# Self edges read from the diagonal, nine gathers and one direct row load, a scan in quarters, a wider prefold

## The edit

The self edges come from the diagonal of the matrix, read once by a strided transfer in stage one, and are taken out of the scan: by a mask after the prefold, or by a negated diagonal added on TensorE. The list of a row has 17 entries, the self edge first; its row is loaded by an ordinary transfer, the other nine dense entries and the spare one are gathered. The scan finds the leaders of four quarters and works on those 32; the prefold covers 2560 columns, so TensorE folds 11 blocks. The completeness sums move to one comparison behind the loop, ScalarE's sum is split in two, the order of the work on VectorE and TensorE in a pass is new, and there are two exceptional groups. In full indentation less two levels:

```diff
...
-K = 16
+K = 17
...
-PAIRS = 2
...
-SCAN = 5
-DECODE = 6
+SCAN = 6
...
-EXC = 3
+SUM_AT = 5120
+EXC = 2
...
+QUARTERS = 4
+QW = FW // QUARTERS
+SPAN = 512
+PRE_BLOCKS = 5
+APART = 5
...
+diagonal = t["adj"].rearrange("a b -> (a b)")[0:(N - 1) * (N + 1) + 1:N + 1].rearrange("(t p) -> p t", p=P).unsqueeze(2)
...
+            sp.dma_start(code[:, :, 0:1], diagonal, allow_slow_non_contiguous=True).then_inc(consts_in, 16)
...
-    rest = sb("rest", [P, FW], c=c2)
-    code = sb("code", [P, 2, K], c=c2)
+    minus = sb("minus", [P, 2, P], c=c2)
+    leaders = sb("leaders", [P, 2, 8 * QUARTERS], c=c2)
+    value = sb("value", [P, NT, K], U32, c=c2)
...
+    column = sb("column", [P, 3, K], U32, c=c2)
...
+    def is_merged(tile):
+        return tile * P // SPAN % (2 * APART) < PRE_BLOCKS
...
+                def load_self(tile):
+                    n = tile % NEARS
+                    wait(sp, summed, (tile - NEARS) * NG + 1)
+                    sp.dma_start(near[:, n * SLOTS, :], node_table[tile * P:(tile + 1) * P, :]).then_inc(self_in[n], 16)
...
+                    if 1 <= i <= NT:
+                        load_self(i - 1)
...
+                DIRECT = [b for b in range(2 * FOLDS) if not (b < PRE_BLOCKS or 0 <= b - 2 * APART < PRE_BLOCKS)]
+                PARTS = len(DIRECT) + PRE_BLOCKS
+
+                def order(tile):
+                    own = tile * P // SPAN
+                    return sorted([(b, False) for b in DIRECT], key=lambda x: x[0] != own) + [(b, True) for b in range(PRE_BLOCKS)]
+
                 def fold(tile, parts):
-                    u = tile % 2
+                    u, blocks = tile % 2, order(tile)
                     for n in parts:
-                        j, side = divmod(n, 2)
-                        at = slice(side * 512, (side + 1) * 512)
+                        block, merged = blocks[n]
+                        side = block % 2
                         if n == 0:
                             pe.wait_ge(adj_in[u], (tile // 2 + 1) * 16)
-                            wait(pe, scanned, (tile - 2) * SCAN + 3)
-                        if j < FOLDS - 2 * PAIRS:
-                            g, src = j + PAIRS, adj[:, u, (j + PAIRS) * FW + side * 512:(j + PAIRS) * FW + (side + 1) * 512]
-                        else:
-                            if n == 2 * (FOLDS - 2 * PAIRS):
-                                pe.wait_ge(prefolded, tile + 1)
-                            h = j - (FOLDS - 2 * PAIRS)
-                            g, src = FOLDS - PAIRS + h, half[:, u, h * FW + side * 512:h * FW + (side + 1) * 512]
-                        mm = pe.matmul(p_f[u][:, at], fold_diag[:, g * P:(g + 1) * P], src,
-                                       start=j == 0, stop=j == FOLDS - PAIRS - 1)
+                            wait(pe, scanned, (tile - 1) * SCAN)
+                        if n == len(DIRECT):
+                            pe.wait_ge(prefolded, tile + 1)
+                        g = block // 2 + (APART if merged else 0)
+                        src = half[:, u, :] if merged else adj[:, u, :]
+                        same = [m for m in range(PARTS) if blocks[m][0] % 2 == side]
+                        mm = pe.matmul(p_f[u][:, side * SPAN:(side + 1) * SPAN], fold_diag[:, g * P:(g + 1) * P],
+                                       src[:, block * SPAN:(block + 1) * SPAN], start=n == same[0], stop=n == same[-1])
+                        if n == 0 and not is_merged(tile):
+                            pe.wait_ge(negated, unmerged(tile) + 1)
+                            at = tile * P % FW
+                            mm = pe.matmul(p_f[u][:, at:at + P], fold_diag[:, g * P:(g + 1) * P], minus[:, u, :],
+                                           start=False, stop=False)
...
+                pe.wait_ge(consts_in, 16 * len(consts) + 16)
                 fold(0, range(PARTS))
                 for i in range(NT + 3):
                     folds = i + 1 < NT
+                    if i >= 3:
+                        add_up(i - 3)
                     if folds:
                         fold(i + 1, range(0, 2))
-                    if 0 <= i - 2 < NT:
-                        bring_back(i - 2)
-                    if i >= 3:
-                        add_up(i - 3)
                     if i < NT:
                         find_offsets(i)
                     if folds:
-                        fold(i + 1, range(2, 5))
+                        fold(i + 1, range(2, 4))
+                    if 0 <= i - 2 < NT:
+                        bring_back(i - 2)
+                    if folds:
+                        fold(i + 1, range(4, 5))
                     if i < NT:
                         send_columns(i)
                     if folds:
-                        fold(i + 1, range(5, 8))
+                        fold(i + 1, range(5, PARTS - 2))
                     if 0 <= i - 2 < NT:
                         give_weights(i - 2)
                     if folds:
-                        fold(i + 1, range(8, PARTS))
+                        fold(i + 1, range(PARTS - 2, PARTS))
...
+                def sum_edges(tile, part):
+                    at = (slice(0, SUM_AT), slice(SUM_AT, N))[part]
+                    act.wait_ge(counted, 3 * tile + 1)
+                    nc.scalar.activation(seen[:, at], adj[:, tile % 2, at], ACT.Abs,
+                                         accum_out=totals[:, part, tile:tile + 1]).then_inc(counted, 1)
...
                 for i in range(NT + 2):
                     if i + 1 < NT:
                         count_edges(i + 1)
+                        sum_edges(i + 1, 0)
                     if i >= 2:
                         exponentials(i - 2)
                     if i + 1 < NT:
-                        sum_edges(i + 1)
+                        sum_edges(i + 1, 1)
...
-                        for k in range(k0, k1):
+                        for k in range(max(k0, 1), k1):
...
+                dve.wait_ge(consts_in, 16 * len(consts) + 16)
...
+                def scan_row(tile):
+                    u, at = tile % 2, tile * SCAN
+                    first, second = code[:, tile, 1:9], code[:, tile, 9:17]
+                    dve.wait_ge(folded, tile + 1)
+                    for c in range(QUARTERS):
+                        ins = v.max(leaders[:, 0, 8 * c:8 * c + 8], p_f[u][:, c * QW:(c + 1) * QW])
+                    ins.then_inc(scanned, 1)
+                    dve.wait_ge(scanned, at + 1)
+                    v.max(first, leaders[:, 0, :]).then_inc(scanned, 1)
+                    dve.wait_ge(scanned, at + 2)
+                    v.match_replace(leaders[:, 1, :], first, leaders[:, 0, :], 0.0).then_inc(scanned, 1)
+                    v.max_index(place[:, u, 1:9], first, p_f[u][:]).then_inc(scanned, 1)
+                    dve.wait_ge(scanned, at + 3)
+                    v.max(second, leaders[:, 1, :]).then_inc(scanned, 1)
+                    dve.wait_ge(scanned, at + 5)
+                    v.max_index(place[:, u, 9:17], second, p_f[u][:]).then_inc(scanned, 1)
 
                 def prefold(tile):
                     u = tile % 2
                     dve.wait_ge(adj_in[u], (tile // 2 + 1) * 16)
                     wait(dve, folded, tile - 1)
-                    v.scalar_tensor_tensor(half[:, u, :], adj[:, u, 0:PAIRS * FW], 2.0 ** (16 * (FOLDS - PAIRS)),
-                                           adj[:, u, (FOLDS - PAIRS) * FW:N], ALU.mult, ALU.max).then_inc(prefolded, 1)
+                    width, far = PRE_BLOCKS * SPAN, APART * FW
+                    ins = v.scalar_tensor_tensor(half[:, u, :], adj[:, u, 0:width], 2.0 ** (16 * APART),
+                                                 adj[:, u, far:far + width], ALU.mult, ALU.max)
+                    if not is_merged(tile):
+                        ins.then_inc(prefolded, 1)
+                        return
+                    ins.then_inc(merged_raw, 1)
+                    at = tile * P % (APART * FW)
+                    dve.wait_ge(merged_raw, tile + 1 - unmerged(tile))
+                    v.tensor_tensor(half[:, u, at:at + P], half[:, u, at:at + P], apart[:], ALU.mult).then_inc(prefolded, 1)
+
+                def negate_self(tile):
+                    if is_merged(tile):
+                        return
+                    wait(dve, folded, tile - 1)
+                    v.tensor_scalar(minus[:, tile % 2, :], ident[:], code[:, tile, 0:1], -1.0, ALU.mult, ALU.mult).then_inc(negated, 1)
 
...
-                    dve.wait_ge(scanned, tile * SCAN + 4)
-                    v.scalar_tensor_tensor(spare_seen[:], code[:, tile % 2, DENSE:K], 0.0, spare_one[:], ALU.is_gt, ALU.mult,
...
-                        v.scalar_tensor_tensor(gone[:], code[:, u, :], 0.0, absent[:], ALU.is_equal, ALU.mult,
-                                               accum_out=missing[:, T]).then_inc(decoded, 1)
+                        v.tensor_scalar(gone[:], code[:, tile, :], 0.0, -BIG, ALU.is_le, ALU.mult).then_inc(decoded, 1)
...
```

(115 more changed lines are left out.)

50 lines of the change are left out of this document (12 added, 38 removed).

## The computation

```python
_a = jax.random.bernoulli(jax.random.fold_in(_gk, 2), 0.000488281, (8192, 8192))
_a = jnp.logical_or(_a, jnp.swapaxes(_a, -1, -2))
_a = jnp.logical_or(_a, jnp.eye(8192, dtype=bool))
adj = _a * jax.random.uniform(key3, (8192, 8192), jnp.float32, 0.05, 1)
...
def _L0_gnn_ref(x, adj_matrix, W, We, be, a_src, a_dst, Wr, br):   # H = 8, D = 32, n = 8192
    h = (x @ W.T).reshape(n, H, D)
    s_src = jnp.einsum('nhd,hd->nh', h, a_src)
    s_dst = jnp.einsum('nhd,hd->nh', h, a_dst)
    attn = s_src[:, None, :] + s_dst[None, :, :]
    attn = attn + adj_matrix[:, :, None] * We[:, 0] + be
    attn = jnp.where((adj_matrix > 0)[:, :, None], attn, -jnp.inf)
    attn = jax.nn.softmax(jax.nn.leaky_relu(attn, 0.2), axis=1)
    h_out = jnp.einsum('ijh,jhd->ihd', attn, h).reshape(n, H * D)
    return h_out + x @ Wr.T + br
...
x = x + _L0_gnn_ref(_layernorm(x), adj, ...)
x = x + _L0_ffn_ref(_layernorm(x)[None], ...)[0]
```

## Baseline

| what | us |
|---|---|
| timed runs, median (three) | 1941.15 |
| profiled execution, its own time | 1936.55 |
| its span | 1934.8 |
| 500 to 1100 us of the adjacency stage: VectorE busy | 594.89 of 600 |
| same: TensorE busy | 587.39 of 600 |
| same: ScalarE busy | 517.28 of 600 |
| same: GpSimd busy (gather instructions) | 480.05 of 600 |
| same: DMA share, rate | 0.90, 342 GB/s |
| slice stage, 1560 to 1600 us: VectorE busy | 38.69 of 40 |

### Profiler output for the unedited kernel

One profiled execution on the slowest core, in us unless ns is written; L12 is line 12 of the kernel. 1 busy time (PEld: TensorE's weight loads), 2 busy tenths in 40 slices (PEclk: granted clock), 3 DMA queues, 4 the chain that ended last, 5 costly groups with the idle time before them and its releaser, 6 DMA issues. The chain is left out here.

```text
span 1934.8 us, 24801 instructions
## 1 busy us (share of the span) xinstructions
PE 1710.3 (88%) x5994; PEld 1035.3 (54%) x5994; DVE 1597.2 (83%) x4485; ACT 1254.7 (65%) x1715; POOL 1192.2 (62%) x1015
## 2 busy tenths in 40 slices
PE   7997899999999999999999999838888878764898
PEld 6883455555555555555555555524333534433777
DVE  5663899999999999999999999958999999525222
ACT  2336888888888888888888888407766566321000
POOL 2333777787877787878877787742254746700630
PEclk9998899999999999999999999869999999866899
DMA  6676888888989898989889888323242411130476
GB/s 188 195 264 227 330 336 339 339 338 339 344 341 349 340 348 337 343 330 348 341 341 353 345 338 340 120 86 145 81 167 68 163 53 58 49 132 1 131 211 181
DMA packets 137276, 468.15 MB, mean 242 GB/s; under 512 B 26296, under 2 KB 87903, under 8 KB 128630
## 3 DMA queue, kind: packets, MB, share of 16 engines
q1 hardware_dynamic: 88450, 361.11, 49.4%
q0 software_dynamic: 38256, 96.42, 15.5%
q10 hardware_dynamic: 10448, 9.26, 1.4%
HBM read 436.57 MB, written 52.04 MB: 253 GB/s over the span
## 5 line engine op out<-in xcount | busy, mean ns | idle before, releaser
L714 POOL DMA_INDIRECT near<-node_table,column x640 | 793.2, 1239 | 213.1 <-issue 189.5
L616 PE MATMUL p_f<-adj,fold_diag 128*128 128x512 f32 x1024 | 490.4, 614 | 11.9 <-PEq L322 9.7
L680 ACT ACTIVATE seen<-adj 128x8192 bf16<-128x8192 f32 x64 | 450.0, 7031 | 46.6 <-DMA adj<-in_adj 35.4
L685 ACT ACTIVATE seen<-adj 128x8192 bf16<-128x8192 f32 x64 | 449.0, 7015 | 0.1
L629 PE MATMUL p_o<-near,ident 128*128 128x256 f32 x1280 | 298.2, 389 | 0.0
L616 PEld LDWEIGHTS p_f<-adj,fold_diag 128*128 128x128 f32 x1024 | 187.4, 194 | 203.8 <-issue 187.3
L629 PEld LDWEIGHTS p_o<-near,ident 128*128 128x128 f32 x1280 | 243.5, 194 | 31.8
L616 PE MATMUL p_f<-half,fold_diag 128*128 128x512 f32 x512 | 234.4, 600 | 0.0
L1258 ACT ACTIVATE ex<-logit,top 128x64 f32<-128x64 f32 x536 | 178.7, 335 | 64.7 <-DVE top L1185 64.4
L552 DVE TENSOR_TENSOR near<-near,w 128x1280 f32<-128x1280 f32 x128 | 190.3, 1488 | 0.1
L1424 POOL TENSOR_TENSOR slice_sum<-slice_sum,sw 128x512 f32<-128x512 f32 x66 | 85.0, 1287 | 164.1 <-DVE sw L1195 163.7
(11 more groups left out here) (311 smaller groups left out, 2866.9 us busy)
## 6 DMA issues: line engine op xcount, KB each, us to landing
adj<-in_adj SPq DMA_DIRECT2D x64, 4096.0 KB, 14.7
slice_weights_t<-sw_t SPq DMA_DIRECT2D x67, 256.0 KB
big<-slice_weights_t SPq DMA_DIRECT2D x67, 256.0 KB, 3.1
near<-node_table,column POOLq DMA_INDIRECT x640
node_table<-row_out SPq DMA_DIRECT2D x64, 132.0 KB, 3.3
resid<-residual_rows SPq DMA_DIRECT2D x64, 132.0 KB, 2.9
x_rows<-resid SPq DMA_DIRECT2D x64, 128.0 KB, 1.7
x<-x_rows SPq DMA_DIRECT2D x8, 1024.0 KB, 5.8
```

Source lines behind the costliest of these rows:

```text
L616: mm = pe.matmul(p_f[u][:, at], fold_diag[:, g * P:(g + 1) * P], src, start=j == 0, stop=j == FOLDS - PAIRS - 1)
L680: nc.scalar.activation(seen[:], adj[:, u, :], ACT.Sign, accum_out=count[:, tile:tile + 1]).then_inc(counted, 1)
L685: nc.scalar.activation(seen[:], adj[:, u, :], ACT.Abs, accum_out=total[:, tile:tile + 1]).then_inc(counted, 1)
L714: pool.indirect_dma_start(out=near[:, n * SLOTS + k, :], out_offset=None, in_=node_table, in_offset=bass.IndirectOffsetOnAxis(ap=by, axis= ...
```

## A guess before measuring

The prediction took VectorE to set the adjacency stage's period. It summed 1941 + 19 (adjacency) - 37 (third group) + 10 (late comparison, diagonal) = 1933 us, called 1930, range 1885 to 1972.

## Measured

Faster: a run takes 1.2% less time than it did.

The changed kernel takes 1915.29 us (median of four, 1911.29 to 1917.73) against 1938.39 us of the kernel before in the same comparison: 0.9875 of its time, 95% interval 0.9852 to 0.9897, or 23 us less. The profiled executions have spans of 1934.8 and 1913.4 us, 21.4 us apart. The starts and ends of the stages in the two traces split this difference without a remainder.

The account below looks back on a forecast made before the run.

Parts of the forecast that it names:

- The third group: Slice stage: dropping the third exceptional group takes 14 us from the loop, 20 from the tail, 3 from the final stage: -37.
- The length of a tile of the adjacency stage: Adjacency stage: a tile goes from 16.6 to about 16.9 us, or +19 us over 64 tiles.
- 0.8 us less work: VectorE per adjacency tile: scans save about 1.45 us, sums 0.2; prefold adds 0.55, masking or negating 0.25.
- steps that depend on each other: VectorE per adjacency tile: scan, decoding and softmax tail no longer interleaved, so dependent steps wait for each other, about 0.4 us.
- a round trip over TensorE inside one tile: Adjacency stage: spare_dst to TensorE, one fold, columns matmul, before VectorE may go on; some 0.7 us not covered.
- Which engine set the length of a tile before: Adjacency stage: three engines full; with one gather and one fold less, GpSimd and TensorE stand below VectorE, which sets the period.
- The late comparison and the load of the diagonal: The late comparison and the diagonal's 8192 single elements cost about 5 us each, +10 us in the sum.
- The strongest way to be slower: Adjacency stage: TensorE round trip exposed in full, every tile 17.3 us, +45 us, ending at 1960; slower overall had chance 0.33.

## Looking back

### Why the prediction was right, and where its terms were off

**The cause of the outcome.** The kernel is faster because it has two exceptional groups instead of three (groups of 128 rows that are recomputed during the slice stage). With three groups put back and all else of the change kept it takes 1954.4 us, 0.8% more than the kernel before. The slice stage got 42.2 us shorter; the adjacency stage, where all the new code lies, got 17 us longer. The prediction had both signs: -37 us for the third group and +19 us for the adjacency stage.

**The third group (forecast: 14 us from the loop over the 64 tiles of the slice stage, 20 from the steps that stand alone behind its last tile, 3 from the final stage).** The total was close, 36.5 us against 37, and that was luck: the shares were not. The tail behind the last tile gave 30.5 us and the loop 6.7 us. In the loop VectorE has 27.0 us less to do (busy 329.0 of 351.7 us before, 302.0 of 345.0 after), so the loop is less bound by VectorE than the prediction took it; what else holds it was not tested. Behind the last tile the last steps of the third group ran one after another, with VectorE busy 17.9 of the 44 us from 1659 to 1703 us. One group less behind this tail gave 5.0 us. The last stage gave nothing back: from the last logit to the end the kernel takes 5.7 us more. With three groups put back it takes 227.5 us, against 230.8 with two and 225.1 in the kernel before; why was not tested.

**The length of a tile of the adjacency stage (forecast +0.3 us; measured +0.30).** The prediction read 16.6 us before and forecast 16.9; from scan to scan it is 16.75 and 17.05. Forecast were 0.8 us less work, 0.4 us more for steps that depend on each other and 0.7 us of waiting for a round trip over TensorE inside one tile. The sum held because a larger saving met a larger loss, which is luck too. With the changed arithmetic in the old order of work VectorE's work falls from 16.61 to 15.51 us, 1.1 less; the new order gives 0.63 back (16.14 us); idle time grows by 0.77 us, of which 0.59 is the wait for the matmul that sends VectorE the columns of the lent lanes. With that matmul moved ahead of a fold, a tile is 0.2 us shorter and the kernel takes 1903.2 us.

**The saving in work had no effect in either order.** In the old order a tile takes 17.10 us, although VectorE has 1.1 us less to do than in the kernel before. With three quarters of each matrix load it takes 16.86 us, so the load is 0.24 us of this. The rest shows in the traces, without a run that tests it: for 5.65 us of a tile TensorE works without a pause from what VectorE handed over to the answer that VectorE needs. In the kernel before VectorE filled this stretch with 6.30 us of work; in the old order with the shorter loads it waits 1.2 us in it. In the rest of the tile VectorE's way grew from 10.45 to 11.21 us, by the wider prefold and by the mask or the negation of the self edges.

**Which engine set the length of a tile before.** The prediction said VectorE, not GpSimd. Right: VectorE was busy 594.9 of 600 us, and without one of the eleven gathers the kernel before takes 0.9992 of its time, though GpSimd's 1.24 us of instruction and 0.3 us of issue for each gather filled every tile.

**The late comparison and the load of the diagonal (forecast 5 us each, +10 us).** This term of the sum was wrong. The seven steps of the comparison, which checks the edge lists once behind the adjacency loop, take VectorE 7.4 us (1273.3 to 1280.7 us). They fill time in which VectorE would have waited for TensorE's sums: one tile earlier it waited 4.73 us at this place, and behind the comparison it waited 0.37 us. The comparison in turn kept TensorE idle for 1.76 us, until VectorE handed over spare_dst, what the lent lanes need:

```profile
1266.72 0.21 DVE L894 TENSOR_TENSOR z<-score,p_spare 128x56 f32<-128x56 f32 x1 [4.73 <-PE p_spare L676]
...
1280.93 0.43 PE L676 MATMUL p_spare<-spare_dst,owner 128*128 128x56 f32 x2 [1.76 <-DVE spare_dst L888]
```

So some 1.8 us of the 7.4 lay on the path (an estimate from TensorE's 1.76 us). From the last scan to the last sum the kernel takes 45.6 us where it took 42.6, from there to the first logit 28.4 where it took 30.8: together 0.6 us more. The diagonal's 8192 single elements landed 7.0 us after they were asked for, and no cost of them shows: the first scan starts at 172.4 us, before at 175.0. In the other runs with the diagonal it starts between 172.5 and 175.2 us, so an earlier start is not shown either. This term is most of the miss: the sum of the forecast was 1933 us (called 1930) and 1915 was measured, and 12 of these 18 us are the 10 us charged here against the 2.0 us by which these stretches got shorter (-2.6 and +0.6). The third group and what lies behind it came within 0.5 us of the forecast.

**The strongest way to be slower** (every tile 17.3 us) did not come: it took the way over TensorE as exposed in full, about 1.1 us by its own sum, and VectorE's wait was 0.59 us.

### What to carry to other kernels

A change of many parts should be split by stage marks before it is credited: here the part that touched one constant brought all of the gain. When one engine is full and a neighbour looks full, take work from the neighbour alone and see whether the period moves; eleven gathers and ten took the same time. Before taking work from the full engine, see in which stretch of the tile it lies. Here 1.1 us less work gave nothing (16.75 us became 17.10 in the old order), as the saving lay where VectorE waits for TensorE's answer and the new work lay elsewhere. Place what TensorE needs early, and what comes back late.

### What the runs showed of the hardware

Two VectorE instructions with no wait between them overlap, and a wait takes that away. In the changed kernel the 0.28 us instruction that writes minus starts at 709.23 us and the next at 709.43, 0.08 us before its end; the 0.20 us MAX8 over 32 leaders starts at 702.83 and the load that waits for it at 703.06, 0.03 us after its end. That is 0.11 us for each dependent step. With the steps interleaved as in the kernel before, VectorE was busy 0.63 us less in a tile, for the same arithmetic. About half of this is single instructions that were recorded as shorter (the one that writes past: 0.30 instead of 0.46 us on average); why is not shown. The Trainium skill, "VectorE: DVE Perf Modes", section "Rules for kernel authors", advises to minimise the number of instructions, not the semaphores, as each instruction drains the pipeline in any case. Here the wait itself cost time, as the starts above show, and the same arithmetic with its dependent steps apart was busy 15.51 and with them together 16.14 us, so the measurement decides.

A small transfer asked for right behind a large one on the same queue lands late: the self rows (132 KB) landed 14.2 us after their issue where they were asked for behind the matrix tile (the run with the columns matmul first) and 3.7 us where they were asked for ahead of it (the run with the old order). The Trainium skill, "DMA: Bandwidth & Descriptors", section "Queues, rings and completion order", has each DMA engine take the descriptors of a queue in ring order; the trace agrees. The new kernel can afford the late landing, since no wait for the self rows shows in its trace.

A gather did not get quicker when there were fewer: in the kernel before it took 1240 ns on average with eleven in a tile, and 1308 ns with ten.
